# A recommendation tower on one core: a shared factor of four products read from PSUM, and two PSUM tiles merged

## What was changed

ACT copies operand 0, the first factor of four of the seven products, into a two-bank PSUM tile `ps_a`, and DVE reads it there; the order of the products changes so that these four come first. `ps_h` has one bank instead of two, and x is turned into `ps_t`, which the turned sums use as well; the waits follow from that. `turn_x` and `gram` come one product later.

```diff
-PRODUCTS = [(0, 1), (0, 2), (1, 2), (0, 3), (1, 3), (2, 3), (0, 4)]
+PRODUCTS = [(0, 1), (0, 2), (0, 3), (0, 4), (1, 2), (1, 3), (2, 3)]
+BY_FIRST = 4
-        ps_h = ctx.enter_context(nc.psum_tensor("ps_h", [P, 2, 512], F32))
+        ps_h = ctx.enter_context(nc.psum_tensor("ps_h", [P, 512], F32))
+        ps_a = ctx.enter_context(nc.psum_tensor("ps_a", [P, 2, 512], F32))
         ps_t = ctx.enter_context(nc.psum_tensor("ps_t", [P, 512], F32))
-        ps_x = ctx.enter_context(nc.psum_tensor("ps_x", [P, 512], F32))
...
             def sum_product(c, t):
                 pe.wait_ge(z_made, TILES * c + t + 1)
+                if t == 0 and c > 0:
+                    pe.wait_ge(h_copied, c)
...
             def turn_h(c):
                 pe.wait_ge(h_copied, c + 1)
-                if c > 0:
-                    pe.wait_ge(hx_copied, c)
+                pe.wait_ge(x_copied, c + 1)
...
             def turn_x(c):
                 pe.wait_ge(gathered[c], 16 * NS[c])
                 if c > 0:
-                    pe.wait_ge(x_copied, c)
+                    pe.wait_ge(hx_copied, c)
...
-                    if t == 2:
+                    if t == 3:
                         turn_x(c)
-                    if t in (3, 4) and c > 0:
-                        gram(c - 1, t - 3)
+                    if t in (4, 5) and c > 0:
+                        gram(c - 1, t - 4)
...
+            def copy_first(c):
+                act.wait_ge(loaded[0][c % 2], 16 * (c // 2 + 1))
+                if c > 0:
+                    act.wait_ge(z_made, TILES * (c - 1) + BY_FIRST)
+                act.copy(ps_a[0:X3, :, 0:COLS[c] // 2],
+                         by_half(ops[:, c % 2, 0, 0:COLS[c]])).then_inc(first_copied, 1)
...
+            copy_first(0)
             act.wait_ge(zeros_made, 1)
             for c in range(CHUNKS):
...
                 copy_x(c)
+                if c < LAST:
+                    copy_first(c + 1)
                 if c > 0:
                     for k in range(BANKS[c - 1]):
                         copy_gram(c - 1, k)
...
                 if t == 0:
-                    dv.wait_ge(loaded[a][c % 2], use)
-                k = TILES * c + t
+                    dv.wait_ge(first_copied, c + 1)
                 if k >= Z_SLOTS:
                     dv.wait_ge(summed, k - Z_SLOTS + 1)
-                dv.tensor_tensor(z[:, k % Z_SLOTS, 0:COLS[c]], ops[:, c % 2, a, 0:COLS[c]], ops[:, c % 2, b, 0:COLS[c]],
+                first = ps_a[0:X3, :, 0:COLS[c] // 2] if a == 0 else by_half(ops[:, c % 2, a, 0:COLS[c]])
+                dv.tensor_tensor(by_half(z[:, k % Z_SLOTS, 0:COLS[c]]), first, by_half(ops[:, c % 2, b, 0:COLS[c]]),
                                  ALU.mult).then_inc(z_made, 1)
```

More of the change, by code:

```diff
@@ L159, in dlrm_tower @@
         zeros_made = sem("zeros_made")
+        first_copied = sem("first_copied")
         z_made = sem("z_made")
@@ L200, in x_parts, with by_half @@
         def x_parts(c):
-            return ps_x[:, 0:WINDOWS[c] * X3].rearrange("p (w f r) -> p r w f", w=WINDOWS[c], r=RS)[:, 0:RUNS[c]]
+            return ps_t[:, 0:WINDOWS[c] * X3].rearrange("p (w f r) -> p r w f", w=WINDOWS[c], r=RS)[:, 0:RUNS[c]]
         def by_run(ap, c):
             return ap.rearrange("p (r w) f -> p r w f", w=WINDOWS[c])
+        def by_half(ap):
+            return ap.rearrange("p (s n) -> p s n", s=2)
         def gram_part(dst, row, rows, odd, c, k):
@@ L252, in sum_product @@
                 pe.wait_ge(z_made, TILES * c + t + 1)
+                if t == 0 and c > 0:
+                    pe.wait_ge(h_copied, c)
                 half = COLS[c] // 2
                 for s in range(2):
-                    mm = pe.matmul(ps_h[s * J:(s + 1) * J, c % 2, 0:half], w_pair[:, t, :],
+                    mm = pe.matmul(ps_h[s * J:(s + 1) * J, 0:half], w_pair[:, t, :],
                                    z[:, (TILES * c + t) % Z_SLOTS, s * half:(s + 1) * half],
@@ L270, in turn_x @@
                 if c > 0:
-                    pe.wait_ge(x_copied, c)
+                    pe.wait_ge(hx_copied, c)
                 for w in range(WINDOWS[c]):
-                    mm = pe.transpose(ps_x[:, w * X3:(w + 1) * X3], xg[:, c % XG_SLOTS, w * P:(w + 1) * P],
+                    mm = pe.transpose(ps_t[:, w * X3:(w + 1) * X3], xg[:, c % XG_SLOTS, w * P:(w + 1) * P],
                                       id32[0:X3, 0:X3])
@@ L371, in _ @@
             pe.wait_ge(fin1_copied, 2)
-            top1_banks = [ps_h[:, 0, :], ps_h[:, 1, :], ps_t[:, :], ps_x[:, :]]
+            top1_banks = [ps_h[:, :], ps_a[:, 0, :], ps_t[:, :], ps_a[:, 1, :]]
             for m in range(M1 // P):
@@ L391, in copy_h @@
                 act.wait_ge(summed, TILES * (c + 1))
-                act.copy(h_sb[:, c % 2, 0:COLS[c] // 2], ps_h[:, c % 2, 0:COLS[c] // 2]).then_inc(h_copied, 1)
+                act.copy(h_sb[:, c % 2, 0:COLS[c] // 2], ps_h[:, 0:COLS[c] // 2]).then_inc(h_copied, 1)
             def copy_hx(c):
@@ L474, in _ @@
             copy_conv2(1)
-            relu1(1, 0, ps_h[:, 0, :])
+            relu1(1, 0, ps_h[:, :])
             relu1(1, 2, ps_t[:, :])
@@ L482, in make_z @@
                 a, b = PRODUCTS[t]
-                use = 16 * (c // 2 + 1)
-                dv.wait_ge(loaded[b][c % 2], use)
+                k = TILES * c + t
+                if t < BY_FIRST:
+                    dv.wait_ge(loaded[b][c % 2], 16 * (c // 2 + 1))
                 if t == 0:
-                    dv.wait_ge(loaded[a][c % 2], use)
-                k = TILES * c + t
+                    dv.wait_ge(first_copied, c + 1)
                 if k >= Z_SLOTS:
                     dv.wait_ge(summed, k - Z_SLOTS + 1)
-                dv.tensor_tensor(z[:, k % Z_SLOTS, 0:COLS[c]], ops[:, c % 2, a, 0:COLS[c]], ops[:, c % 2, b, 0:COLS[c]],
+                first = ps_a[0:X3, :, 0:COLS[c] // 2] if a == 0 else by_half(ops[:, c % 2, a, 0:COLS[c]])
+                dv.tensor_tensor(by_half(z[:, k % Z_SLOTS, 0:COLS[c]]), first, by_half(ops[:, c % 2, b, 0:COLS[c]]),
                                  ALU.mult).then_inc(z_made, 1)
@@ L506, in _ @@
             dv.tensor_copy(fin1[:, 0:n], ps_f[:, 1, 0:n]).then_inc(fin1_copied, 1)
-            for m, bank in ((1, ps_h[:, 1, :]), (3, ps_x[:, :])):
+            for m, bank in ((1, ps_a[:, 0, :]), (3, ps_a[:, 1, :])):
                 dv.wait_ge(top1_done, M1 // P + m + 1)
```

## The program it belongs to

```python
e = stack([tbl_f[ids[:, f]] for f in range(39)], axis=1)         # (512, 39, 32)
def cin(h0, h, W):                                               # W: (39 * Fi, 128)
    return einsum('bid,bjd,ijk->bkd', h0, h, W.reshape(39, Fi, 128))
conv1 = cin(e, e, W1)
hidden1, final1 = conv1[:, :64], conv1[:, 64:]
conv2 = cin(e, hidden1, W2)
z = sum(concatenate([final1, conv2], axis=1), axis=2)            # (512, 192)
h = relu(concatenate([z, dense_ctx], axis=1) @ W_top1 + b_top1)  # 208 -> 512
h = relu(h @ W_top2 + b_top2)                                    # 512 -> 256
y = h @ W_top3                                                   # 256 -> 1
```

## Where the time went without the edit

| | |
|---|---|
| time, median of 3 | 322.02 us (318.96 to 322.66) |
| the profiled execution | 324.75 us, its span 322.6 us |
| busy: PE, DVE, ACT, POOL | 253.1, 148.5, 157.6, 200.9 us |
| chain of waits: POOL, PE, issue | 40%, 37%, 11% of the span |
| POOL, 172 gathers | 200.7 us, mean 1167 ns |
| DVE, 154 products of operands | 134.7 us, mean 931 ns |
| ACT, turned sums `hx<-ps_t`; first x part `hx<-ps_x` | mean 473 ns; mean 354 ns |
| PE, two turns of x, at 243.72 us in the chain | 0.35 us |
| granted clock, 20 to 220 us; 220 to 280 us | 0.80 to 0.88; 1.00 |

### Profiler output for the unedited kernel

The page is one execution under the profiler, slowest core; times in us unless marked ns, Lnnn a source line. Parts: engine busy times, 40 slices in busy tenths (PEclk is TensorE's granted clock), DMA queues, the critical chain, the costliest instruction groups (busy, mean ns, idle before and its releaser), DMA issues.

```text
span 322.6 us, 3578 instructions
## 1 busy us (share of the span) xinstructions
PE 253.1 (78%) x1227; PEld 121.7 (38%) x1227; DVE 148.5 (46%) x164; ACT 157.6 (49%) x340; POOL 200.9 (62%) x176
## 2 busy tenths in 40 slices
PE   0006297995996995995787789999999999965996
PEld 0002032441341441441333335555444454444965
DVE  2917165365366266256266367347347347300011
ACT  0000335673763673772836726438368558784001
POOL 4778788788778788788787778878778600000000
PEclk9999878696996798796979959999999999997899
DMA  7646657657657746756657756765855854100000
GB/s 246 222 131 166 171 161 210 188 142 211 184 149 207 205 135 197 220 141 176 178 156 205 210 156 175 230 168 138 231 155 157 253 170 112 40 2 0 0 2 0
DMA packets 27279, 49.98 MB, mean 155 GB/s; under 512 B 5984, under 2 KB 14432, under 8 KB 27134
## 3 DMA queue, kind: packets, MB, share of 16 engines
q1 hardware_dynamic: 20282, 43.58, 44.2%
q0 software_dynamic: 5504, 2.61, 6.3%
q10 hardware_dynamic: 1476, 3.57, 3.2%
HBM read 44.56 MB, written 5.15 MB: 154 GB/s over the span
## 4 chain that ended last, share of the span: by engine, by line
POOL 40%; PE 37%; issue 11%; DMA 6%; ACT 4%; SPq 1%; DVE 1%; POOLq 0%
POOL xg L244 40%; PE ps_h L255 13%; PE ps_f L292 6%; PE ps_g L285 5%; PE ps_f L301 3%; DMA ops<-spill 2%; DMA xg<-table_in,idx 2%; PE ps_t L265 2%; DMA spill<-xg 1%; PE ps_f L316 1%; PE ps_x L273 1%; PE ps_f L310 1%; PE ps_f L309 1%; ACT gram_g L410 1%; ACT gram_x L412 1%
## 5 line engine op out<-in xcount | busy, mean ns | idle before, releaser
L244 POOL DMA_INDIRECT xg<-table_in,idx x172 | 200.7, 1167 | 55.9 <-issue 52.1
L490 DVE TENSOR_TENSOR z<-ops 117x768 f32<-117x768 f32 (+1 forms) x154 | 134.7, 931 | 128.1 <-DMA ops<-spill 125.1
L255 PE MATMUL ps_h<-z,w_pair 117*64 117x384 f32 (+1 forms) x616 | 140.6, 556 | 59.8 <-DVE z L490 59.7
L255 PEld LDWEIGHTS ps_h<-z,w_pair 117*64 117x64 f32 x616 | 35.9, 148 | 112.3 <-DVE z L490 57.4
L285 PE MATMUL ps_g<-xdiag,hx 128*103 128x156 f32 x256 | 47.9, 327 | 0.4 <-ACT hx L397 0.4
L285 PEld LDWEIGHTS ps_g<-xdiag,hx 128*103 128x103 f32 x256 | 36.2, 180 | 28.0 <-issue 27.4
L397 ACT COPY hx<-ps_t 128x384 f32<-128x384 f32 (+1 forms) x22 | 10.4, 473 | 72.4 <-PE ps_t L265 72.4
L405 ACT COPY xdiag<-ps_x 32x234 f32<-32x234 f32 (+1 forms) x88 | 30.0, 341 | 0.8
L410 ACT COPY gram_g<-ps_g 64x240 f32<-64x240 f32 (+1 forms) x43 | 24.5, 569 | 9.9 <-PE ps_g L285 8.0
L412 ACT COPY gram_x<-ps_g 39x240 f32<-39x240 f32 (+1 forms) x43 | 24.3, 565 | 0.5
L413 ACT COPY gram_x<-ps_g 39x228 f32<-39x228 f32 (+1 forms) x43 | 23.4, 545 | 0.5
(11 more groups left out here) (59 smaller groups left out, 74.2 us busy)
## 6 DMA issues: line engine op xcount, KB each, us to landing
ops<-spill SPq DMA_DIRECT2D x105, 351.0 KB
spill<-xg SPq DMA_DIRECT2D x42, 117.0 KB
xg<-table_in,idx POOLq DMA_INDIRECT x172, 4.3
w_c<-w_c_in ACTq DMA_DIRECT2D x1, 1280.0 KB, 7.3
w_t<-w_t_in ACTq DMA_DIRECT2D x2, 512.0 KB
w_f<-w_f_in ACTq DMA_DIRECT2D x1, 640.0 KB, 9.0
ops<-spill SPq DMA_DIRECT2D x5, 117.0 KB
w_pq<-w_pairs_in ACTq DMA_DIRECT2D x1, 204.8 KB
```

Source lines behind the costliest of these rows:

```text
L244: gp.indirect_dma_start(out=xg[:, c % XG_SLOTS, n * D:(n + 1) * D], out_offset=None, in_=table, in_offset=bass.IndirectOffsetOnAxis(ap=idx ...
L255: mm = pe.matmul(ps_h[s * J:(s + 1) * J, c % 2, 0:half], w_pair[:, t, :], z[:, (TILES * c + t) % Z_SLOTS, s * half:(s + 1) * half], start= ...
L490: dv.tensor_tensor(z[:, k % Z_SLOTS, 0:COLS[c]], ops[:, c % 2, a, 0:COLS[c]], ops[:, c % 2, b, 0:COLS[c]], ALU.mult).then_inc(z_made, 1)
```

## Expected

POOL's gathers were taken to bound the kernel before until about 185 us, then TensorE; after the change, a new loop paces the first 13 chunks. Sum: 322 + 3.5 (those chunks) + 5 (end) + 1 (start) = 331.5 us, range 323 to 343.

## Measured

New time over old: 1.049, so slower.

The changed kernel took 337.13 us (median of 4, 336.35 to 337.38) against 321.63 us before in the same comparison: ratio 1.049, interval 1.042 to 1.056, so 4.9% slower. The profiled execution took 337.35 us, its span is 335.5 us; before 324.75 and 322.6. Some executions of one kernel come out slow, some per cent longer and at times at a lower clock; ratios compare fast executions only, so a ratio here need not be the quotient of two medians.

A forecast was written before the change was run, and what follows sets the result against it.

The forecast's parts named there:

- POOL's gain: POOL's gathers: about 1 us less per chunk, 12 us over twelve chunks; the freed POOL was to bring nothing.
- The loop's length: Round from a chunk's first product to ACT's copy of its sums: 12.4 us on average, against POOL's 11.9 before.
- The sum of its pieces: TensorE's products and turns 4.0 us, then ACT's copies: 11.5 us, 11.8 with semaphores; near 14 at the low clock.
- The size of the loss in the first 13 chunks: 13 chunks from 28 us, at 12.4 us each, were to end at 189 us, 3 to 4 us later than before.
- The end: TensorE stage: the last two full chunks lose 2.4 and 1.5 us, the smaller last chunk 1; about 5 us.

## Afterwards

### Why the prediction was right

The direction, the mechanism and the range held: 331.5 us was forecast, 323 to 343, and 337.1 measured. The rise was 15.5 us where 9.5 were forecast. The traces explain 12.9 of it: the profiled execution of the kernel before took 324.75 us, 3.1 above its median.

**The cause.** Cutting the bank for the pair sums from two to one makes TensorE's first product of each chunk wait until ACT has copied the sums of the chunk before. ACT does that last, behind eight Gram copies and all that these wait for, and the change also put x's turn one product later and a copy of 0.77 us in front of them. The round so formed took 12.75 us a chunk, from chunk 1 to chunk 12, against 11.94 before, although the mean granted clock from 40 to 180 us was higher (0.88, before 0.84). The number that shows it: TensorE stood 41.6 us waiting for that copy; with two banks again in the first fourteen chunks, all else of the change kept, the time was 321.5 us, as before the change (321.7), and with four of the eight Gram copies moved behind the copy of the sums, the same work in another order, it was 316.9 us.

**POOL's gain was read rightly, a little large, and it did bring nothing in this kernel.** The forecast took 12 us off POOL's first twelve chunks because DVE would read the first factor of four of seven products from PSUM. Measured: the gathers of the first 13 chunks took 9.7 us less (120.8 to 111.1), those of all chunks 16.3 us less, at a mean of 1072 instead of 1167 ns, and the last gather began at 239.6 us instead of 256.1. POOL was on 7% of the chain afterwards, so no time came back. Without the loop it does count: with two banks in the first fourteen chunks, TensorE reached the turn of chunk 18's sums 8.2 us earlier than before, and lost 5.3 of that in the last chunks, where the single bank remained. With four Gram copies moved, the time went to 316.9 us, 1.3% under the kernel before (interval 0.3 to 2.2%); SyncE's write of x and the issue of its reading back then led.

**The loop's length was nearly right: 12.4 us forecast, 12.75 measured from chunk 1 to chunk 12 (12.5 from chunk 2 to chunk 11).** The sum of its pieces, 11.8 us at the high clock, met 11.44; at the low clock 13.0 to 14.0 came where 14 was said.

**The size of the loss in the first 13 chunks was too small.** "13 chunks from 28 us end at 189, 3 to 4 us later than before": chunk 13 began at 195.9 us, 11.8 us later than before, and the turn behind its second product came 9.5 us later. The mis-sized term is the average of 12.4 us a chunk, where 12.9 were measured from the first product at 28.2 us: too many rounds at the high clock were assumed (only three of eleven were), so chunks 2 to 12 took 140.3 us instead of 136.4, and chunks 0 and 1, where the operands come slowly, were given the same length and took 27.4 instead of 24.8. The comparison with before was short too: 189 us is 4.9 us behind the first product of chunk 13 in the kernel before (184.07); 3 to 4 us counts from the multiplication at 185.30, which made the second.

**A term was left out that helped.** In the kernel before, TensorE worked through chunk 13 without a pause, but at a granted clock of 0.53 up to 195 us: 16.5 us from turn to turn. In the changed kernel the same 67 instructions took 13.1 us, at a clock of 1.00. That gave 3.4 us back, from the clock alone. The next five chunks, whose dense layers cover the wait, gave 1.0 more. The forecast is nearer than its terms because this omitted gain made up for a part of what the first 13 chunks lost beyond it; that is luck.

**The end was a little short.** Forecast: 2.4 and 1.5 us in the last two full chunks, 1 in the small one, about 5 in all. Measured between the turns of chunks 18 and 21: 6.8 us, then 1.0 more in the last dense layers. The sum of what the turns show is 9.5 - 3.4 - 1.0 + 6.8 + 1.0 = 12.9 us, the difference of the spans.

**How much each part has in it.** One bank alone, put into the kernel before, cost about 4 us (325.7 us, ratio 1.018, interval 1.008 to 1.028). Turning x a product earlier in the changed kernel brought 337.1 down to 327.2 us. Taking the operand copy out, and with it POOL's relief, brought nothing (339.5 us): it did shorten the wait, from 3.3 to 2.65 us, but four products in a row then ran at 1.4 us instead of 0.75 in five of eleven rounds. That gaps and clock are linked was tried by filling the gap with turns of a constant tile: the clock rose from 0.88 to 0.93, chunk 13 began 8.9 us earlier, and the time was 331.1 us. Why the shorter gap of the kernel without the copy left TensorE longer at the low clock is open; so is what merging the two tiles costs, which no run changed by itself.

### What to carry to other kernels

A second buffer is worth what stands between the release of the first and its next use, so before giving one away, write down the round from one use to the next through every engine's program order, at the clock that this stage really has, and compare it with the pace of whatever leads. A released resource (here POOL's 16 us) pays only if nothing new becomes slower than the old leader. When an in-order engine must release something that another waits for, put that copy ahead of work whose reader comes late: moving four copies took 20 us off, more than the 15.5 that the change had cost.

### What the runs showed of the hardware

- In the changed kernel none of the 48 gathers on POOL that ran beside DVE products with one operand in PSUM, and beside no others, took more than 1.00 us; the 28 beside products with both operands in SBUF took 1.43 us on average, from 1.00 to 1.68. The 11 that ran beside both kinds took 1.00 us at most, as the third one here. POOL's and DVE's timelines over one chunk:

```profile
89.65 1.00 POOL L249 DMA_INDIRECT xg<-table_in,idx  x1 [0.31 <-issue]
90.95 0.99 POOL L249 DMA_INDIRECT xg<-table_in,idx  x1 [0.30 <-issue]
92.25 1.00 POOL L249 DMA_INDIRECT xg<-table_in,idx  x1 [0.30 <-issue]
93.55 1.44 POOL L249 DMA_INDIRECT xg<-table_in,idx  x1 [0.30 <-issue]
```

```profile
88.83 3.55 DVE L507 TENSOR_TENSOR z<-ps_a,ops 117x768 f32<-117x768 f32 x4 [6.86 <-issue]
92.30 2.69 DVE L507 TENSOR_TENSOR z<-ops 117x768 f32<-117x768 f32 x3
```

  The Trainium skill, "GPSIMD Engine Reference", section "1. Specifications", says that GpSimd's SBUF interfaces are shared with VectorE, with contention from DVE instructions that have two SBUF inputs; this trace agrees, and adds the size, 0.43 us a gather on average.
- The low clock came behind gaps of 3.3 us, but also of 2.65, and with the gap filled down to 1.9 us four rounds of eleven still had a low stretch; behind equal gaps of 3.3 us some rounds ran at the high clock throughout. A round at the low clock took 13.0 us instead of 11.4 in the changed kernel, and 13.7 instead of 10.9 in the one without the operand copy.
- In the changed kernel ACT's copy of 117 x 768 floats from SBUF to PSUM took 0.79 us, less than two copies of 384 columns from PSUM to SBUF (0.48 each).
- DVE's product of 117 x 768 floats took 927 ns with one operand in PSUM and 926 with both in SBUF, means of the changed kernel's page.
- With the same number of instructions (67), TensorE was busy for 16.5 us at a granted clock of 0.79 and for 13.1 us at 1.00.
